# First attention: key and value rows repeated over partitions by DMA, the fourth round's products on GpSimd

### What does this kernel compute?

```python
qkv = x @ Wqkv.T                                  # 12 heads of hs = 16
q, k, v0 = jnp.split(qkv, 3, axis=-1)             # each to (B, 12, T, 16)
v = jnp.einsum('bhti,bhtj,eij->bhte', k, v0, Wv.reshape(16, 16, 16)) + bv
k_cum, v_cum = jnp.cumsum(k, axis=2), jnp.cumsum(v, axis=2)
K, V = sums of k and v over 18 aligned sets of 16 to 128 tokens, from k_cum and v_cum
att = softmax([q K^T * scale, masked; q . K_tail * scale])
out = (att[:-1] @ V + att[-1:] * V_tail) @ Wproj.T
```

### What does the change do?

Keys and first values, once copied from PSUM, are stored by four DMAs to a scratch in device memory, one row per feature of a head, and read back by six DMAs that repeat the rows over 128 partitions (`kv_rep`, two buffers, one per parity of the batch). `heads_out`, `spread_v`, the matrix `spread` and its PSUM are gone. VectorE makes the products of rounds 0 to 2 from `kv_rep`; GpSimd those of round 3, in a third product buffer. The projection to q, k and v moves one iteration earlier, several parts move within their engines' tables, and with the free PSUM `p_vd`, `p_c` and `p_w` get banks of their own, so that waits on their reuse fall away.

```diff
         qkv = [sb(f"qkv{p}", [GF, 3 * G, T]) for p in range(2)]
-        v0x = [sb(f"v0x{i}", [128, NM, T]) for i in range(2)]
-        outer = [sb(f"outer{i}", [128, NM, 2, T]) for i in range(2)]
+        kv_rep = [sb(f"kv_rep{p}", [128, 3, G, HG, T]) for p in range(2)]
+        kv_rows = [[nc.dram_tensor(f"a0_{n}_rows{p}", (HS, G * HG * T), F32, kind="Internal").ap() for n in "kv"]
+                   for p in range(2)]
+        outer = [sb(f"outer{i}", [128, NM, 2, T]) for i in range(3)]
...
         p_x = ps("p_x", [128, 512])
+        p_d = ps("p_d", [128, 512])
         p_q = ps("p_q", [128, 2, 512])
-        p_e = ps("p_e", [128, NM, 512])
         p_v = ps("p_v", [128, 512])
         p_a = ps("p_a", [128, 512])
+        p_m = ps("p_m", [128, 2, 512])
         p_xt = p_x[0:GF, 0:G * T].rearrange("p (g t) -> p g t", g=G)
-        p_vd = p_x[0:NG, 0:G * GF].rearrange("p (g f) -> p g f", g=G)
+        p_vd = p_d[0:NG, 0:G * GF].rearrange("p (g f) -> p g f", g=G)
...
-        p_c = p_q[0:GF, 0, 0:G * T].rearrange("p (g t) -> p g t", g=G)
-        p_w = p_q[0:GF, 1, 0:G * T].rearrange("p (g t) -> p g t", g=G)
+        p_c = p_m[0:GF, 0, 0:G * T].rearrange("p (g t) -> p g t", g=G)
+        p_w = p_m[0:GF, 1, 0:G * T].rearrange("p (g t) -> p g t", g=G)
 
...
+        def of_keys(p, r):
+            g, odd = ROUNDS[r]
+            return kv_rep[p][:, 0:2, g, odd::2, :].rearrange("p a m t -> p m a t")
+
+        def of_values(p, r):
+            g, odd = ROUNDS[r]
+            return kv_rep[p][:, 2, g, odd::2, :].unsqueeze(2).broadcast_to([128, NM, 2, T])
+
...
+            def repeat_rows(b, p):
+
+                sp.wait_ge(qkv_copied, 2 * b + 2)
+                for g in range(G):
+                    for n in range(2):
+                        sp.dma_start(kv_rows[p][n].rearrange("i (g h t) -> g h i t", g=G, h=HG)[g],
+                                     qkv[p][:, 2 + 2 * n + g, :]).then_inc(kv_stored, 16)
+                sp.wait_ge(kv_stored, 64 * b + 64)
+                for g in range(G):
+                    of_group = slice(g * HG * T, (g + 1) * HG * T)
+                    for a in range(3):
+                        if a < 2:
+                            rows = kv_rows[p][0][8 * a:8 * a + 8, of_group].unsqueeze(1).broadcast_to([8, HS, HG * T])
+                        else:
+                            rows = kv_rows[p][1][:, of_group].unsqueeze(0).broadcast_to([8, HS, HG * T])
+                        sp.dma_start(kv_rep[p][:, a, g, :, :].rearrange("p h t -> p (h t)"), rows
+                                     ).then_inc(kv_rep_in[p][g], 16)
+
             def main(b, p, place):
                 place(0)
 
-            staged(sp, main, {0: [(load, 2), (residual, -2), (store, -2)]})
+            staged(sp, main, {0: [(load, 2), (residual, -2), (repeat_rows, 1), (store, -2)]})
...
+            def last_products(b, p):
+                pool.wait_ge(kv_rep_in[p][G - 1], 24 * b + 48 - 24 * p)
+                wait_reuse(pool, bilin_done, NRD * b)
+                nc.gpsimd.tensor_tensor(outer[2][:], of_keys(p, NRD - 1), of_values(p, NRD - 1), ALU.mult
+                                        ).then_inc(last_ready, 1)
+
...
-            staged(pool, main, {0: [(v_sums, -1), (root, 2), (k_sums, 1)]})
+            staged(pool, main, {0: [(root, 2), (v_sums, -1), (last_products, 0), (k_sums, 1)]})
 
...
-            def products(b, r):
-                dve.wait_ge(v0_copied, NRD * b + r + 1)
-                wait_reuse(dve, bilin_done, NRD * b + r - 1)
-                nc.vector.tensor_tensor(outer[r % 2][:], p_e[:, :, 0:2 * T].rearrange("p m (a t) -> p m a t", a=2),
-                                        v0x[r % 2][:].unsqueeze(2).broadcast_to([128, NM, 2, T]), ALU.mult
-                                        ).then_inc(outer_ready, 1)
+            def products(b, p, r):
+                g, odd = ROUNDS[r]
+                if odd == 0:
+                    dve.wait_ge(kv_rep_in[p][g], 24 * b + 48 - 24 * p)
+                wait_reuse(dve, bilin_done, NRD * b + (r - 1 if r == 2 else -1))
+                nc.vector.tensor_tensor(outer[r % 2][:], of_keys(p, r), of_values(p, r), ALU.mult).then_inc(outer_ready, 1)
 
...
                 for r in range(NRD):
                     place((r, 0))
-                    products(b, r)
+                    if r < NRD - 1:
+                        products(b, p, r)
                     place((r, 1))
 
             staged(dve, main, {
-                (0, 1): [(context, -2), (scan_v, -1), (scale_logits, 0)],
-                (1, 1): [(shift_logits, 0), (statistics, 2)],
+                (0, 1): [(context, -2), (statistics, 2), (scan_v, -1), (scale_logits, 0)],
+                (1, 1): [(shift_logits, 0)],
                 (2, 1): [(sum_weights, 0), (scan_k, 1)],
                 (3, 1): [(divide, 0), (residual, -2)]})
 
...
+                    if i == 0:
+                        wait_reuse(act, logits_done, b - 1)
+                    else:
+                        wait_reuse(act, outer_ready, (NRD - 1) * (b - 1))
+                        wait_reuse(act, last_ready, b - 1)
                     nc.scalar.copy(qkv[p][:, 3 * i:3 * i + 3, :],
                                    p_q[0:GF, i, 0:3 * T].rearrange("p (o t) -> p o t", o=3)).then_inc(qkv_copied, 1)
                 return part
-
-            def spread_v(b, r):
-                act.wait_ge(spread_done, NRD * b + r + 1)
-                wait_reuse(act, outer_ready, NRD * b + r - 1)
-                nc.scalar.copy(v0x[r % 2][:], p_e[:, :, 2 * T:3 * T]).then_inc(v0_copied, 1)
 
...
             def main(b, p, place):
                 for r in range(NRD):
-                    place((r, 0))
-                    spread_v(b, r)
-                    place((r, 1))
+                    place(r)
 
             staged(act, main, {
-                (0, 1): [(copy_vt, -1)],
-                (1, 1): [(copy_qkv(0), 1), (exponentials, 0)],
-                (2, 1): [(normalise, 2), (copy_qkv(1), 1), (copy_turned, -1)],
-                (3, 1): [(copy_xt, 2)]})
+                0: [(copy_vt, -1)],
+                1: [(normalise, 2), (exponentials, 0)],
+                2: [(copy_turned, -1), (copy_xt, 2)],
+                3: [(copy_qkv(0), 2), (copy_qkv(1), 2)]})
 
...
-            def heads_out(b, p, r):
-
-                g, odd = ROUNDS[r]
-                wait_reuse(pe, outer_ready, NRD * b + r)
-                for a in range(3):
-                    for m in range(NM):
-                        rows = slice(32 * m, 32 * m + 32)
-                        src = qkv[p][rows, 2 + g, :] if a < 2 else qkv[p][rows, 4 + g, :]
-                        mm = nc.tensor.matmul(p_e[:, m, a * T:(a + 1) * T], spread[rows, 2 * m + odd, a, :], src,
-                                              start=True, stop=True, tile_position=(32 * m, 0))
-                mm.then_inc(spread_done, 1)
-
             def contract(b, r):
                 g, odd = ROUNDS[r]
-                pe.wait_ge(outer_ready, NRD * b + r + 1)
+                if r < NRD - 1:
+                    pe.wait_ge(outer_ready, (NRD - 1) * b + r + 1)
+                else:
+                    pe.wait_ge(last_ready, b + 1)
                 if r == 0:
                     wait_reuse(pe, vt_copied, b)
                 for a in range(2):
                     for m in range(NM):
                         mm = nc.tensor.matmul(p_vt[32 * m:32 * m + 32, g, :],
-                                              wv_pad[:, a, (1 - odd) * HS:(3 - odd) * HS], outer[r % 2][:, m, a, :],
+                                              wv_pad[:, a, (1 - odd) * HS:(3 - odd) * HS], outer[r % 2 if r < NRD - 1 else 2][:, m, a, :],
                                               start=(odd == 0 and a == 0), stop=(odd == 1 and a == 1),
                                               tile_position=(0, 32 * m), skip_group_check=True)
...
             def context(b, p):
                 pe.wait_ge(turned_copied, 2 * b + 2)
-                pe.wait_ge(qkv_copied, upto(2 * b, 6, 2 * B))
+                wait_reuse(pe, ct_ready, b)
...
-                    heads_out(b, p, r)
                     if r > 0:
                         contract(b, r - 1)
                     place(r)
 
             staged(pe, main, {
                 0: [(last_round, -1), (context, -2), (logits, 0)],
-                1: [(project_in(0), 1)],
-                2: [(project_in(1), 1), (turn, -1)],
-                3: [(project_out, -2), (turn_in, 2)]})
+                2: [(turn, -1), (turn_in, 2)],
+                3: [(project_out, -2), (project_in(0), 2), (project_in(1), 2)]})
 
 
 NCH1 = -(-2 * S // 128) + 8
```

More of the change, by code:

```diff
@@ L107, in attention0_consts @@
     wproj = sb("wproj", [GF, G, D])
-    spread = sb("spread", [GF, HG, 3, 128])
     wv_pad = sb("wv_pad", [128, 2, 3 * HS])
@@ L115, in attention0_consts @@
     consts = [(ident[:], c["ident"]), (wqkv[:], c["wqkv"]), (wproj[:], c["wproj"]),
```

(16 more changed lines are left out.)

### Where does the old version spend its time?

One profiled execution on the slowest core, in us unless ns is written; L12 is line 12 of the kernel. 1 busy time (PEld: TensorE's weight loads), 2 busy tenths in 40 slices (PEclk: granted clock), 3 DMA queues, 4 the chain that ended last, 5 costly groups with the idle time before them and its releaser, 6 DMA issues. The chain is left out here.

```text
span 2383.5 us, 59094 instructions
## 1 busy us (share of the span) xinstructions
PE 1957.5 (82%) x22242; PEld 1581.8 (66%) x22242; DVE 1267.5 (53%) x3165; ACT 765.1 (32%) x1998; POOL 913.7 (38%) x1325
## 2 busy tenths in 40 slices
PE   3799999998424999999939999999999634298993
PEld 2688888887213888888838888888888521045662
DVE  6477777776566222222216666666666572053444
ACT  0244444433200222222214444444444211023551
POOL 5233333332101677777632222222222016602444
PEclk7899999999655999999969999999999867598996
DMA  8100000000205776666513333333333322102335
GB/s 187 55 25 26 26 22 24 26 26 21 81 10 170 232 197 195 188 191 192 146 39 98 94 89 92 90 90 91 92 91 89 118 46 75 68 0 79 101 96 229
DMA packets 139629, 226.85 MB, mean 95 GB/s; under 512 B 20366, under 2 KB 110844, under 8 KB 132669
## 3 DMA queue, kind: packets, MB, share of 16 engines
q1 hardware_dynamic: 102846, 123.56, 18.3%
q0 software_dynamic: 35136, 100.92, 15.4%
q10 hardware_dynamic: 1536, 0.89, 0.1%
HBM read 169.99 MB, written 64.25 MB: 98 GB/s over the span
## 5 line engine op out<-in xcount | busy, mean ns | idle before, releaser
L960 ACT ACTIVATE a_ex<-a_p_s,a_ntop 128x164 f32<-128x164 f32 (+1 forms) x512 | 168.2, 395 | 285.9 <-DVE a_ntop L881 252.0
L881 DVE TENSOR_REDUCE a_ntop<-a_p_s 128x3 f32<-128x492 f32 x192 | 116.3, 606 | 209.9 <-PE a_p_s L1034 209.8
L1964 ACT ACTIVATE s_hid<-s_p_h,s_w 128x256 f32<-128x256 f32 x288 | 112.8, 474 | 299.6 <-PE s_p_h L1994 279.8
L2005 PE MATMUL s_p_y<-s_w,s_hid 128*128 128x192 f32 x1152 | 201.5, 328 | 0.0
L349 DVE TENSOR_TENSOR a_outer<-a_p_e,a_v0x 128x984 f32<-128x984 f32 x128 | 151.4, 1183 | 89.2 <-ACT a_v0x L433 51.7
L2005 PEld LDWEIGHTS s_p_y<-s_w,s_hid 128*128 128x128 f32 x1152 | 185.4, 190 | 8.3 <-issue 8.3
L1024 PE MATMUL a_p_s<-a_qk,a_qh_a 128*32 128x164 f32 x2688 | 181.0, 308 | 0.0
L1024 PE MATMUL a_p_s<-a_qk,a_qh_b 128*32 128x164 f32 x1344 | 179.7, 306 | 0.0
L808 POOL TENSOR_TENSOR a_hbias<-a_hres,a_bo 84x384 f32<-84x384 f32 x32 | 32.1, 1004 | 379.7 <-DMA a_hres<-h 379.7
L1008 PE MATMUL a_p_t<-a_ident,a_ex 128*84 128x128 f32 (+1 forms) x1024 | 146.7, 276 | 28.2 <-ACT a_ex_t L950 21.4
L1921 DVE COPY s_xt<-s_p_x 128x512 f32<-128x512 f32 x48 | 33.2, 692 | 254.0 <-PE s_p_x L1975 175.9
(11 more groups left out here) (341 smaller groups left out, 4493.9 us busy)
## 6 DMA issues: line engine op xcount, KB each, us to landing
a_q_rep<-a_q_rows SPq DMA_DIRECT2D x96, 336.0 KB
slots<-in_a_pad SPq DMA_DIRECT2D x32, 272.8 KB, 3.2
s_x<-slots SPq DMA_DIRECT2D x45, 194.0 KB
a_hb<-h SPq DMA_DIRECT2D x128, 63.0 KB
a_hres<-h SPq DMA_DIRECT2D x128, 63.0 KB
s_back<-picked SPq DMA_DIRECT2D x12, 576.0 KB, 11.7
f_h<-h SPq DMA_DIRECT2D x8, 768.0 KB
rows<-f_rows SPq DMA_DIRECT2D x1, 4100.0 KB
```

The costliest lines, as they stand in the source:

```text
L881: nc.vector.tensor_reduce(ntop[0:rows, QG * k:QG * k + n], p_s[0:rows, k % 2, 0:n * T].rearrange("p (i t) -> p i t", i=n), AX, ALU.max, ne ...
L960: a = nc.scalar.activation(ex[k % 3][0:rows, sl, :], p_s[0:rows, k % 2, sl * T:(sl + 1) * T], ACT.Exp, bias=ntop[0:rows, at:at + 1])
L2005: mm = nc.tensor.matmul(p_y[:, ch % 2, a * D:(a + 1) * D], hidden(ch, k)[:, a * 128:(a + 1) * 128], w[ch % SL][:, W2 + k * D:W2 + (k + 1) ...
```

### How long did it take before?

| what | before |
|---|---|
| median of the timed runs | 2394.37 us |
| profiled execution | 2385.3 us |
| its span in the trace | 2383.5 us |
| mean granted TensorE clock | 0.902 of full speed |
| TensorE busy | 1957.5 us (82%) |
| VectorE busy | 1267.5 us (53%) |
| ScalarE busy | 765.1 us (32%) |
| GpSimd busy | 913.7 us (38%) |

### What happened to the run time?

Slower: a run takes 16.4% more time than it did.

The changed kernel takes 2785.41 us (median of 10 runs, 2763.13 to 2795.59) against 2392.01 us of the kernel before on the same chips: a ratio of 1.164, 95% interval 1.160 to 1.167, slower by 393 us. The profiled execution took 2784.4 us, its span is 2782.5 us, the mean granted TensorE clock 0.807. GpSimd was busy for 1087.0 us, ScalarE for 698.9 us; TensorE (1956.2 us) and VectorE (1269.1 us) were busy for as long as before, TensorE although the 2304 spreading matmuls, 143.1 us on the page before, are gone: what stays on it ran at a lower clock (0.902 before).

A forecast was written before the change was run, and what follows sets the result against it. The prediction took DMA to become the first attention's bound: 19.5 us of repetition plus 4.5 us of stores and landing, about 24 us a batch for 15.4, 32 x (24 - 15.4) = +275 us, hence 2670 us, range 2530 to 2760.

The forecast's parts named there:

- the repetition of key and value rows by DMA: First attention: six DMAs a batch, 3.02 MB, on 8 of 16 DMA engines, become the bound, about 24 us a batch.
- 19.5 us of repetition: First attention, per batch: the six repeating DMAs move 3.02 MB at 155 GB/s, taking 19.5 us.
- 4.5 us of stores to the scratch and their landing: First attention, per batch: four stores of 63 KB and their landing add about 4.5 us, estimated from two profile slices.
- the 155 GB/s: Rate assumed for the repetition; the second attention's similar DMAs had shown 91 to 157 GB/s.
- stores and repetition do not overlap: First attention: the next batch's stores queue behind the repeating loads, so their 4.5 us add to the 19.5 us.
- 4.2 us of spreading matmuls: First attention, TensorE: four spread groups of 1.11 us, some 4.2 us of overlapping work a batch, leave the engine.
- 11.2 us a batch: First attention: what the engines alone would allow, 15.4 - 4.2 us, once the spreading matmuls are gone.
- a best case of 13.2 us and 2324 us: Strongest rival: repetition on 16 engines, about 10 us, plus 3.2 us of stores and landing a batch; faster had chance 0.1.

### Why was the prediction right about the direction and wrong about the size?

**The main cause, as forecast.** The prediction held that the repetition of key and value rows by DMA, on half of the DMA engines, would become the bound. It did: the change moves 3.02 MB a batch through DMAs whose source begins with a dimension of 8; while they run, the engines' share was 52% and the rate 140 GB/s, and a batch took 27.65 us for 15.41. With the same bytes in an order that begins with 16 the engines were full, the rate was 237 GB/s, and 237 of the 393 lost microseconds came back (2548.0 us). With a third of the bytes left out in the old order 198 us came back. The rule is the one of the Trainium skill, "DMA: Bandwidth & Descriptors", section "Why a DMA increments its semaphore by 16 and not by 1": the largest number up to 16 that divides the slowest dimension of both patterns; these runs agree. The other 154 us belong to a second limit, a loop of waits between the engines, which the prediction did not have.

**The term that was mis-sized.** The prediction's sum was 19.5 us of repetition and 4.5 us of stores to the scratch and their landing, 24 us a batch, hence 2670 us. Measured were 27.65 us and 2785.41. The repetition takes 3.02 MB / 140 GB/s = 21.6 us, since the 155 GB/s were read from the best slices of a shorter transfer (two of 2 us, with 157 and 148 GB/s, among others of 91); and the rest of the period is 6 us, not 4.5. That stores and repetition do not overlap was right: in one batch the stores went out at 422.35 to 425.4 us, and the wait for their landing ended at 431.16, when the repetition ahead of them had ended. How the 6 us divide between this landing and the input rows and results in the same queue, which the sum left out, is not measured. The 3.6 us a batch are 32 x 3.6 = 117 us, the miss of the point; the range's end of 2760 lay 25 us too low.

**The step that failed unnoticed.** The prediction took 4.2 us of spreading matmuls off TensorE's 15.4 us, said that the engines alone would allow 11.2 us a batch, and built on it a best case of 13.2 us and 2324 us should the repetition use 16 engines. With 16 engines a batch took 20.47 us, and with 8 engines and a sixth of the repeated bytes 20.49 us (2565.58 us): even so the changed kernel is slower than before. Two things were wrong in the step. First, what is left on TensorE did not take 11.2 us: with 16 engines it was busy for 139.4 of 200 us, 14.3 us a batch, at a mean granted clock of 0.76 where it had 1.00 before. Second, removing work from the busiest engine does not set the period to what is left on it when the change also re-orders the engines' parts. The new tables put the root (scale and shift from a batch's mean and variance) ahead of the value sums on GpSimd, and the projections behind the turn (transposes of value sums and weights) on TensorE; the statistics stand behind the context's operations on VectorE, as they did before. Each engine takes its parts in order, so within every batch VectorE's statistics wait for TensorE's context, GpSimd's value sums for the root of those statistics, TensorE's turn for the value sums (3.6 us idle), and the context of the next batch for turn and projections. This loop of 20.5 us was hidden behind the repetition's 27.65. With 16 engines and earlier input loads, taking the statistics ahead of the context cut a batch from 20.49 to 18.72 us, and just as far with a sixth of the bytes (18.64 us): so it is a loop of engines, not of DMA. The change's own exchange of root and value sums, and its move of the projections, were not undone in a run of their own.

**Two things that lengthen the loop.** GpSimd's small operations stretch beside VectorE's products: 0.19 us before, 2.17 and 1.45 us now, 3.2 us more in every turn of the loop. They also stretch with the fourth product back on VectorE (2.17 us), so it is not GpSimd's own product that holds them; in the kernel with a sixth of the bytes each ended just behind one of VectorE's products, which now read both inputs from SBUF (412.84 and 412.79 us, 415.14 and 415.08). When the statistics moved, the stretch moved to the value sums (1.61 and 1.63 us for 0.23 and 0.20, 2.8 us together). That fits a cut of 1.8 us where about 4 had been forecast for that run, but is not shown to be its only reason. And TensorE, idle for 3.6 us in each turn, works at the clock of 0.76: the eight matmuls of the output projection took 2.85 us in place of 1.53, most of the way to the factor of two between its two levels, 1.2 and 2.4 GHz. Neither was priced by a run of its own, so how the 5.1 us between 15.41 and 20.5 divide between order, holds and clock stays open.

**What was not the cause.** The 2.27 us product on GpSimd: with 16 engines the kernel took 2548.0 us with it and 2548.09 without it. The input loads stuck behind the repetition: VectorE waits 233 us for them in the changed kernel, yet on another queue the kernel took 2765.13 us, within the spread of the unmoved one (2763.13 to 2795.59), and with 16 engines and the loads ahead 2539.15 us, 1.062 of before (1.055 to 1.068) where it was 1.067 (1.060 to 1.074) with 16 engines alone.

### What carries over to other kernels?

When a DMA repeats rows over partitions, look at the share of the engines while a similar one runs, and not at the bytes alone: a share that stayed at one half was a limit already, and here the order of two dimensions of the source was worth 237 us. Before a gain from an emptied engine is believed, follow the new order of parts on every engine once round the loop, from a part to the same part of the next batch, and remember that the work left on an engine with gaps need not keep its clock. A wait for a load at the end of a full queue tells of the queue, not of the load: moving the load left the time within its spread.

### What did the runs show of the hardware that was not expected?

Twice the engines gave 1.69 times the rate (140 to 237 GB/s) for the same packets: one packet of 3,936 bytes took 238 ns on average in the changed kernel and 265 ns with 16 engines, by the trace's packets from 300 to 500 us.

A GpSimd operation on 84 x 2 values took 0.19 us before the change and up to 2.17 us beside VectorE operations with both inputs in SBUF; the other way round, VectorE's two scans of the keys took 2.28 us beside GpSimd's product and 3.01 us when they started with it, for 0.89 before the change. The Trainium skill, "SBUF — State Buffer", section "Who interferes with whom", says that a VectorE instruction with two SBUF inputs contends with a GpSimd instruction that reads SBUF, that their shared port pair is an exclusive lock, and that issue order decides who blocks. That the two engines hold each other up agrees. The order shows less plainly: in the kernel with a sixth of the bytes the subtraction began at 410.67 us, while VectorE's scan of the values, also with two inputs from SBUF, was running until 411.11; yet it ended at 412.84, behind the product of 411.62 to 412.79, which had started after it, and not behind the scan.
